# Attention over heads: the head sums of all batches kept and weighted in one step, and another order of row statistics and low parts

## What was changed

Head sums: `difference`, `step_exp`, `running_total` and the tiles `step` and `total` go. GpSimd writes the head sum of each of batches 0 to 5 to a place of its own in `part`, and VectorE puts that of batch 6 there too. Once the final maximum is known and the factors exp(maximum of b - final maximum) are there, one VectorE instruction multiplies the seven sums by their factors, and TensorE adds them to the sum of batch 7 by two matmuls with the identity. The heads of batch 7 are added ahead of the values of batch 3.

Order: GpSimd does the low parts of Wv after the head sums of batches 0 and 1. At the start it does the row statistics of batches 0 to 3, then all low parts of Wq, then the other row statistics. VectorE, TensorE and ScalarE take normalising, turning and copying of x in another order around the projections 2 and 3. The bias of the values is added one batch earlier in the loop over scores, and that of batches 3 to 7 is left to the loop of `divide`.

```diff
@@ -168,6 +168,4 @@
         factor = k.sb(ctx, "a0_factor", [P, NB, P])
-        step = k.sb(ctx, "a0_step", [P, P])
         pairs = k.sb(ctx, "a0_pairs", [P, 2 * D])
-        part = k.sb(ctx, "a0_part", [P, 2, P])
-        total = k.sb(ctx, "a0_total", [P, P])
+        part = k.sb(ctx, "a0_part", [P, NB - 1, P])
         inv = k.sb(ctx, "a0_inv", [P, P])
@@ -189,4 +187,4 @@
             "ctx_high", "ctx_low", "xt_low", "s_ready", "half_max", "max_ready", "max_copied", "shifted", "exp_ready",
-            "step_ready", "step_exp", "sum_ready", "part_ready", "total_ready", "spread_ready", "factor_ready", "probs",
-            "o_ready", "o_copied", "y_ready", "added")}
+            "sum_ready", "part_ready", "part_late", "weighted", "spread_ready", "factor_ready", "probs", "o_ready",
+ "o_copied", "y_ready", "added")}
         block = ctx.enter_context(nc.Block())
@@ -234,9 +232,2 @@
 
-            def difference(b):
-
-                pool.wait_ge(S["max_ready"], b + 1)
-                after_first(pool, S["step_exp"], b - 1)
-                nc.gpsimd.tensor_tensor(step[:, :], runmax[:, b - 1, :], runmax[:, b, :], ALU.subtract)\
-                  .then_inc(S["step_ready"], 1)
-
             def head_sum(b):
@@ -248,29 +239,20 @@
                 link(nc.gpsimd.tensor_tensor(pairs[:, 0:D // 2], pairs[:, 0:D // 2], pairs[:, D // 2:D], ALU.add))
-                out = part[:, 1, :] if b else total[:, :]
-                link(nc.gpsimd.tensor_tensor(out, pairs[:, 0:P], pairs[:, P:2 * P], ALU.add))
-
-            def running_total(b, more):
-
-                pool.wait_ge(S["step_exp"], b)
-                link(nc.gpsimd.tensor_tensor(total[:, :], total[:, :], step[:, :], ALU.mult))
-                nc.gpsimd.tensor_tensor(total[:, :], total[:, :], more, ALU.add).then_inc(S["total_ready"], 1)
-                pool.wait_ge(S["total_ready"], b)
+                nc.gpsimd.tensor_tensor(part[:, b, :], pairs[:, 0:P], pairs[:, P:2 * P], ALU.add)\
+                  .then_inc(S["part_ready"], 1)
+                pool.wait_ge(S["part_ready"], b + 1)
 
             link(nc.gpsimd.memset(k.mhalf[:, :], -0.5))
-            for b in range(NB):
+            for b in range(4):
                 k.row_rstd(pool, link, 0, b)
-                if b == 1:
-                    pool.wait_ge(S["w_high"], 1)
-                for c in ({1: (0,), 2: (1,), 3: (2, 3)}.get(b, ())):
-                    w_low(nc.gpsimd, S["wq_low"], wq_parts, 1, c)
-            pool.wait_ge(S["w_high"], 2)
+            pool.wait_ge(S["w_high"], 1)
             for c in range(C):
-                w_low(nc.gpsimd, S["wv_low"], wkv_parts, 0, c)
+                w_low(nc.gpsimd, S["wq_low"], wq_parts, 1, c)
+            for b in range(4, NB):
+                k.row_rstd(pool, link, 0, b)
             for b in range(NB - 2):
-                if b:
-                    difference(b)
                 head_sum(b)
-                if b:
-                    running_total(b, part[:, 1, :])
-            difference(NB - 2)
+                if b == 1:
+                    pool.wait_ge(S["w_high"], 2)
+                    for c in range(C):
+                        w_low(nc.gpsimd, S["wv_low"], wkv_parts, 0, c)
             pool.wait_ge(S["max_ready"], NB)
@@ -279,7 +261,2 @@
               .then_inc(S["spread_ready"], 1)
-            pool.wait_ge(S["part_ready"], 1)
-            running_total(NB - 2, part[:, 0, :])
-            difference(NB - 1)
-            pool.wait_ge(S["step_exp"], NB - 1)
-            nc.gpsimd.tensor_tensor(total[:, :], total[:, :], step[:, :], ALU.mult).then_inc(S["total_ready"], 1)
             for b in range(NB):
@@ -337,4 +314,7 @@
                 if more is not None:
-                    pe.wait_ge(S["total_ready"], NB - 1)
-                    last = nc.tensor.matmul(ps[:, KQ_BANK + b % 2, 0:P], k.ident[:, :], more[:, :], start=False, stop=True)
+                    pe.wait_ge(S["weighted"], 1)
+                    nc.tensor.matmul(ps[:, KQ_BANK + b % 2, :], k.ident[:, :],
+                                     more[:, 0:C, :].rearrange("p b q -> p (b q)"), start=False, stop=False)
+                    last = nc.tensor.matmul(ps[:, KQ_BANK + b % 2, 0:(NB - 1 - C) * P], k.ident[:, :],
+                                            more[:, C:NB - 1, :].rearrange("p b q -> p (b q)"), start=False, stop=True)
                 last.then_inc(S["sum_ready"], 1)
@@ -372,6 +352,7 @@
             turn_rows(0)
-            for u in (2, 3):
-                project(u, wkv_parts, c_parts[:, :, :, 0:HALF], u)
-                turn_rows(u - 1)
+            turn_rows(1)
+            project(2, wkv_parts, c_parts[:, :, :, 0:HALF], 2)
+            turn_rows(2)
             turn_rows(3)
+            project(3, wkv_parts, c_parts[:, :, :, 0:HALF], 3)
             pe.wait_ge(S["wq_low"], C)
@@ -396,4 +377,4 @@
             add_heads(SUM_ON_PE[0])
+            add_heads(SUM_ON_PE[1], more=part)
             values(3)
-            add_heads(SUM_ON_PE[1], more=total)
             values(4)
@@ -420,6 +401,2 @@
 
-            def step_exp(b):
-                act.wait_ge(S["step_ready"], b)
-                nc.scalar.activation(step[:, :], step[:, :], ACT.Exp, scale=scale).then_inc(S["step_exp"], 1)
-
             def copy_x(b):
@@ -444,8 +421,8 @@
             copy_x(0)
+            copy_x(1)
             w_high(1, wq_parts, 1)
             copy_kq(2, kT, 1, 2, 0)
-            copy_x(1)
-            copy_kq(3, kT, 1, 3, 0)
             copy_x(2)
             copy_x(3)
+            copy_kq(3, kT, 1, 3, 0)
             k.arrived(act, "ctxT1")
@@ -467,7 +444,4 @@
                     nc.scalar.activation(e, e, ACT.Exp, scale=scale).then_inc(S["exp_ready"], 1)
-                if b >= 2:
-                    step_exp(b - 1)
             act.wait_ge(S["spread_ready"], 1)
             nc.scalar.activation(factor[:, :, :], factor[:, :, :], ACT.Exp, scale=scale).then_inc(S["factor_ready"], 1)
-            step_exp(NB - 1)
             for b in range(NB):
@@ -517,3 +491,3 @@
                 nc.vector.tensor_reduce(out, ps[:, KQ_BANK + b % 2, :].rearrange("p (c q) -> p q c", c=C),
-                                        AX.X, ALU.add).then_inc(S["part_ready"], 1)
+                                        AX.X, ALU.add).then_inc(S["part_late"], 1)
 
@@ -542,10 +516,23 @@
                   .then_inc(S["pair_low"], 1)
-            for b in range(NB):
+            def stats(b):
                 k.arrived(dve, f"x{b // 2}")
                 k.row_stats(dve, link, b)
-                if b >= 1:
-                    after_first(dve, k.xt_ready, b - 2)
-                    k.normed(dve, 0, b - 1, k.xn[:, (b - 1) % 2, :]).then_inc(k.xn_ready, 1)
-                if b >= 2:
-                    x_low(b - 2)
+
+            def normalise(b):
+                after_first(dve, k.xt_ready, b - 1)
+                k.normed(dve, 0, b, k.xn[:, b % 2, :]).then_inc(k.xn_ready, 1)
+
+            for b in range(4):
+                stats(b)
+                if b == 2:
+                    normalise(0)
+            normalise(1)
+            x_low(0)
+            normalise(2)
+            x_low(1)
+            normalise(3)
+            for b in range(4, NB):
+                stats(b)
+                x_low(b - 2)
+                normalise(b)
                 if b == 5:
@@ -554,4 +541,2 @@
                       .then_inc(S["ctx_low"], 1)
-            dve.wait_ge(k.xt_ready, NB - 2)
-            k.normed(dve, 0, NB - 1, k.xn[:, (NB - 1) % 2, :]).then_inc(k.xn_ready, 1)
             x_low(NB - 2)
@@ -561,11 +546,12 @@
                 shift(b)
-                if 6 <= b:
-                    add_bias(b - 6)
-            add_bias(2)
-            pe_sum(0, part[:, 0, :])
-            add_bias(3)
+                if 5 <= b:
+                    add_bias(b - 5)
+            pe_sum(0, part[:, NB - 2, :])
+            dve.wait_ge(S["part_ready"], NB - 2)
+            dve.wait_ge(S["part_late"], 1)
+            dve.wait_ge(S["factor_ready"], 1)
+            tt(part[:, :, :], part[:, :, :], factor[:, 0:NB - 1, :], ALU.mult).then_inc(S["weighted"], 1)
             pe_sum(1, inv[:, :])
-            dve.wait_ge(S["part_ready"], 2)
+            dve.wait_ge(S["part_late"], 2)
             link(nc.vector.reciprocal(inv[:, :], inv[:, :]))
-            dve.wait_ge(S["factor_ready"], 1)
             share(0, 1)
@@ -576,4 +562,4 @@
                     share(1, NB)
-                if b < 4:
-                    add_bias(4 + b)
+                if b < 5:
+                    add_bias(3 + b)
                 if b >= 2:
```

More of the change, by code:

```diff
@@ L248, in head_sum @@
                 link(nc.gpsimd.tensor_tensor(pairs[:, 0:D // 2], pairs[:, 0:D // 2], pairs[:, D // 2:D], ALU.add))
-                out = part[:, 1, :] if b else total[:, :]
-                link(nc.gpsimd.tensor_tensor(out, pairs[:, 0:P], pairs[:, P:2 * P], ALU.add))
-            def running_total(b, more):
-                pool.wait_ge(S["step_exp"], b)
```

(30 more changed lines are left out.)

## What the kernel has to compute

```python
# x, ctx: (8, 128, 512); 16 heads of 32 channels
def _L0_xattn_ref(q, v, k, Wq, bq, Wk, bk, Wv, bv, head_num):
    def proj(x, W, bias):
        y = x @ W.T + bias
        return y.reshape(b, s, head_num, hd).transpose(0, 2, 1, 3).reshape(b * head_num, s, hd)
    Q, K, V = proj(q, Wq, bq), proj(k, Wk, bk), proj(v, Wv, bv)
    scores = jnp.einsum('bqd,bkd->bqk', Q, K) / jnp.sqrt(jnp.asarray(hd, jnp.float32))
    attn = jax.nn.softmax(scores, axis=0)      # over all batches and heads
    res = jnp.einsum('bqk,bkd->bqd', attn, V)
    return res.reshape(b, head_num, s, hd).transpose(0, 2, 3, 1).reshape(b, s, hd * head_num)

x = x + _L0_xattn_ref(_layernorm(x, axis=-1), ctx, ctx, ...)
x = x + _L0_ffn_ref(_layernorm(x, axis=-1), ...)
# ... three more attentions and three more feed-forward layers
```

## The kernel as it stood

| | |
|---|---|
| time, median of 3 runs | 1328.69 us (1328.65 to 1328.93) |
| profiled execution: its time, its span | 1328.0 us, 1326.1 us |
| mean granted TensorE clock | 0.956 of full speed |
| TensorE matmul (PE) busy | 1192.5 us, 90% |
| VectorE (DVE) busy | 893.8 us, 67% |
| ScalarE (ACT) busy | 419.5 us, 32% |
| GpSimd (POOL) busy | 494.6 us, 37% |

### Its profile

The page is one execution under the profiler, slowest core; times in us unless marked ns, Lnnn a source line. Parts: engine busy times, 40 slices in busy tenths (PEclk is TensorE's granted clock), DMA queues, the critical chain, the costliest instruction groups (busy, mean ns, idle before and its releaser), DMA issues. The chain is left out here.

```text
span 1326.1 us, 17472 instructions
## 1 busy us (share of the span) xinstructions
PE 1192.5 (90%) x5814; PEld 857.6 (65%) x5814; DVE 893.8 (67%) x1561; ACT 419.5 (32%) x1129; POOL 494.6 (37%) x476
## 2 busy tenths in 40 slices
PE   5968598899999999999999999759999799887876
PEld 4856454678777777877777777536788455443543
DVE  5656754877777777777777777544654669737995
ACT  4342121133232232323223232335232144411553
POOL 3084443543443444344344432102120213353551
PEclk8989899899999999999999999979999989988998
DMA  6000240100101010100101000042000300000001
GB/s 231 1 1 1 94 153 17 55 29 29 33 28 37 24 40 24 32 32 25 39 24 40 24 24 1 1 155 102 0 1 0 123 1 1 1 0 1 1 1 64
DMA packets 22713, 49.23 MB, mean 37 GB/s; under 512 B 4289, under 2 KB 5314, under 8 KB 21250
## 3 DMA queue, kind: packets, MB, share of 16 engines
q1 hardware_dynamic: 22658, 48.53, 11.0%
HBM read 46.42 MB, written 2.10 MB: 37 GB/s over the span
## 5 line engine op out<-in xcount | busy, mean ns | idle before, releaser
L901 POOL TENSOR_TENSOR a_qT<-a_turned 128x512 f32<-128x512 f32 x64 | 81.5, 1273 | 271.6 <-DVE a_turned L1121 271.6
L1060 ACT ACTIVATE a_prob<-ps,a_bias 128x128 f32<-128x128 f32 x256 | 90.5, 366 | 174.6 <-DVE a_bias L1150 174.6
L44 PE MATMUL ps<-a_xT,a_wq 128*128 128x512 f32 x288 | 126.1, 438 | 2.7 <-issue 2.6
L44 PE MATMUL ps<-a_wo,a_oT 128*128 (+1 forms) x256 | 112.5, 440 | 10.7 <-DVE a_oT L56 10.7
L1143 DVE COPY_PREDICATED ps<-a_hidden,a_fill 128x512 f32<-128x512 int32 x64 | 71.7, 1121 | 67.3 <-issue 65.3
L46 PE MATMUL ps<-a_xT,a_wq 128*128 128x512 f32 x288 | 114.9, 399 | 0.0
L45 PE MATMUL ps<-a_xT,a_wq 128*128 128x512 f32 x288 | 114.8, 399 | 0.0
L46 PE MATMUL ps<-a_wo,a_oT 128*128 (+1 forms) x256 | 102.3, 399 | 0.0
L45 PE MATMUL ps<-a_wo,a_oT 128*128 (+1 forms) x256 | 101.3, 396 | 0.0
L127 POOL TENSOR_SCALAR varpe<-meanvar 128x1 f32<-128x1 f32 x64 | 30.1, 470 | 184.8 <-DVE meanvar L122 184.8
L1001 PEld LDWEIGHTS ps<-a_kT,a_qT 128*128 128x128 f32 x512 | 66.3, 192 | 41.3 <-issue 38.6
(11 more groups left out here) (322 smaller groups left out, 2871.6 us busy)
## 6 DMA issues: line engine op xcount, KB each, us to landing
a_piece<-in_a_wq SPq DMA_DIRECT2D x32, 256.0 KB, 2.6
a_piece<-in_a_wo SPq DMA_DIRECT2D x32, 256.0 KB, 3.0
f_whole<-in_f_w SPq DMA_DIRECT2D x6, 1024.0 KB, 5.8
ctxT<-in_ctxT SPq DMA_DIRECT2D x3, 1024.0 KB, 9.0
x<-in_x SPq DMA_DIRECT2D x8, 256.0 KB, 8.4
f_w<-in_f_w SPq DMA_DIRECT2D x2, 1024.0 KB, 7.3
a_wk<-in_a_wk SPq DMA_DIRECT2D x8, 256.0 KB, 2.7
a_wv<-in_a_wv SPq DMA_DIRECT2D x1, 2048.0 KB, 12.2
```

The source lines that it names most:

```text
L44: nc.tensor.matmul(out, weights[HI], moving[HI], start=first, stop=False)
L901: nc.gpsimd.tensor_tensor(dst, turned[:, slot, 0, :], turned[:, slot, 1, :], ALU.add)\
L1060: nc.scalar.activation(prob[:, slot, h, :], ps[:, S_BANK, h * P:(h + 1) * P], ACT.Exp, bias=bias[:, slot, h:h + 1], scale=scale, accum_out ...
```

## On the chip

Faster: a run takes 0.93% less time than it did.

The kernel after takes 1316.07 us (median of 4 runs, 1313.94 to 1317.77), the kernel before in the same comparison 1328.67 us (1326.82 to 1328.93). The ratio is 0.9907, 95% interval 0.9890 to 0.9925: 12.6 us less. The profiled execution has a span of 1315.0 us (1326.1 before) at a mean granted clock of 0.959 (0.956).

A forecast was written before the change was run, and what follows sets the result against it. Engines wait in turn, and TensorE's waits in the loop over scores are what the change acts on: 7.39 - 0.5 + 5.03 + 1.88 = 13.8 us, less 1.3, 1.0 and 0.7, leaves 10.8; predicted 1317.3 us, range 1313.0 to 1321.5.

The forecast's parts named there:

- The wait behind the rescaling step: TensorE's scores of batch 4 waited 7.39 us for ScalarE's copies of Q; without rescaling all but half a us goes.
- GpSimd done earlier: Possible extra beyond the 10.8 us sum: GpSimd finishing earlier could add one us of gain.
- The wait for the bias: Values of batch 2 waited 5.03 us for VectorE's bias of batch 0; added one batch earlier, it goes nearly whole.
- The third wait: TensorE's 1.88 us wait is passed over, as batch 7's heads are now added ahead of those values.
- about 1 us for the weighted sums: Added cost: TensorE waits about 1 us for the weighted sums.
- The added matmuls: Two fp32 matmuls of 512 and 384 columns on TensorE, about 1.6 us in place of a small one; 1.3 subtracted.
- One more bias in the last loop: Added cost of 0.68 us in the last loop, which VectorE bounds.
- The first addition: VectorE's first addition to x, at 134.86 before, follows TensorE's values of batches 3 to 7 and moves to about 123.
- The start: New order, but low parts of Wq still end before Q can start: no gain, no loss, within 1 us.
- The strongest way to the other side: Later low parts of Wv and statistics of batches 4 to 7 hold TensorE up, lowering its clock: about 1332 us.
- what is added or passed over behind them: After the first two waits: 1.88 us passed over, less 1.3 for matmuls, 1.0 for weighted sums, 0.7 for the bias.

## Looking back

### Why the prediction was right

The main cause of the measured outcome is that TensorE's two long waits in the loop over scores went, and with them the lower clock behind each. The wait of 7.39 us ahead of the scores of batch 4 shrank to 0.78 us, and the wait of 5.03 us for the bias of batch 0 vanished. The matmuls at half clock had cost 3.0 us behind the first wait and 1.4 us behind the second. From the first scores to the next block 11.6 us went (116.99 to 105.40), of the 12.6 us measured between the medians. What made the waits go was mostly the order of the work. With nothing but the low parts of Wv and the bias moved, the rescaled total still in place, the kernel took 1315.58 us where before took 1326.75, a ratio of 0.9909 against 0.9907 for the whole change, and that stretch was 9.7 us shorter. With the kept sums alone it took 1323.32 us where before took 1328.0, and the stretch was 4.4 us shorter.

The prediction gave 1317.3 us, 1313.0 to 1321.5; measured 1316.07. Point by point:

- The wait behind the rescaling step, 7.39 less 0.5 us. Right in mechanism and size: 6.62 us went. ScalarE's copies of Q no longer stand behind a step that GpSimd has yet to feed. But the prediction took the removal of the rescaling steps as what ends the wait and GpSimd's lateness as given, and the lateness had a cause a step further up: GpSimd idled 31.12 us, to 69.14 us, for the high parts of Wv, while the exponentials of batches 0 and 1, done by 54.7 and 62.0 us, waited to be summed. With the low parts of Wv moved behind two head sums and all rescaling kept, the wait also became 0.78 us, and the kernel took 1318.2 us against 1326.75. So either edit ends this wait.
- The clock behind the waits. The sum had no term for it. It was worth 4.4 us, of which 2.1 us were lost again to new short waits and slower scores, because VectorE then paced the loop (busy 18.58 of 19.00 us).
- GpSimd done earlier, "could add one" us. This term was mis-sized. With the low parts of Wv put back ahead of the head sums in the finished kernel, GpSimd ended its factors at 106.8 us, the weighting waited 8.75 us, and the stretch was 9.2 us longer; the kernel took 1322.91 us where before took 1326.75, so hardly 4 us were left of the gain. The kept sums need to be begun early, and the prediction had treated that move as a risk, not as a condition.
- The wait for the bias, 5.03 us. Right in mechanism: it went whole. With the bias put back one batch later in the finished kernel the wait was 5.51 us, the matmuls behind it came every 0.43 us instead of every 0.23, and the kernel took 1321.81 us where before took 1326.75, 6.6 us more than the finished kernel by the ratios. The Trainium skill, "TensorE: Matmul & The Clock Gate", Part 1, gives start-to-start distances of 426.7 ns at 1.2 GHz and 215.7 ns at 2.4 GHz for 512 columns; the trace agrees with the first and shows some 228 ns for the second.
- The third wait, 1.88 us, counted as gone, and about 1 us for the weighted sums. Both off, in opposite directions: waits of 1.14 us (for the exponentials of batch 7) and 0.69 us (for a bias) took its place, and TensorE waited nothing for the weighted sums. The added matmuls cost 1.6 us as estimated. From the adding of the heads of batch 6 to the first addition to x it took 1.51 us more, where the sum had 0.4.
- One more bias in the last loop, 0.7 us: from the first addition to x to the next block it took 0.90 us more. The first addition moved to 121.24 us, where about 123 was forecast.
- The start, within 1 us: it took 34.49 us instead of 34.90, and 0.72 us came from the data being there earlier in that execution.
- The strongest way to the other side did not come about. TensorE waited 4.35 us in one piece ahead of the first projection of Q, where before it had waited 0.38, 1.59 and 2.61 us, and the clock from the first matmul to the first scores was 0.90 both times. The low parts of Wv were ready before the values of batch 0 were due.

The total was closer than its terms, and that is luck in part. The first two waits were put at 11.9 us, and with the clock they gave 14.0, 2.1 us more; what is added or passed over behind them was put at a loss of 1.1 us, and it cost 2.4, 1.3 us more.

Behind the first block the profiled kernel after took 1166.2 us and the kernel before 1164.6 us, with the same code. Over the kernels profiled that rest lay between 1162.3 and 1166.2 us, so it is the spread of single executions and no effect of the change.

That the parts don't add is the point to take in. Moving the low parts of Wv took 7.8 us off the stretch, keeping the sums 4.4 us, but both remove the same 6.6 us wait. The kept sums have a price of their own, 2.4 to 3.3 us behind the heads of batch 6, for the two matmuls, the later bias of batch 3 and what waits there. They pay it back only where the rescaled total would be late. With the low parts of Wv moved and the bias left late, it was not: the kernel with the sums kept (and the new start) took 1321.81 us, the one without 1318.2. With both moved, the total that GpSimd finished at 108.4 us was what the reduction at 109.31 waited for, and keeping the sums, with batch 7's heads added earlier, took 1.9 us off the stretch in one pair of executions. The ratios, 0.9909 and 0.9907, don't show that gain. Which of those two gives it wasn't tried apart.

### What to carry to other kernels

When an engine idles long ahead of one instruction whose input is late, look at what stands behind it in its order: here 31 us of idle GpSimd lay ahead of two head sums whose inputs were ready, and filling it (7.8 us of the stretch) was worth more than taking the rescaling out (4.4 us). Before work is removed from a helper engine, ask whether its order or its amount is late, and check that the last result now comes earlier. Count a TensorE wait of some 5 us as the wait plus the matmuls at half clock behind it, here 5 us plus 1.4 to 2.4, and then ask which engine will pace the loop once the wait is gone.

### What the runs showed of the hardware

After waits of 5.02 to 5.51 us TensorE ran at half clock (granted clock 0.50). This lasted 3.2 us in the kernel before (101.74 to 104.9), 4.9 us in the kernel after with the late bias (94.27 to 99.1), and 5.3 and 5.4 us with only the low parts of Wv moved and with only the sums kept. So the price of much the same wait varied by 1 us between executions: the twelve matmuls behind it took 4.45, 5.2, 5.4 and 5.4 us, against 3.0 us at full clock. Behind the wait of 7.39 us the half clock lasted 6.6 us, behind one of only 3.34 us (low parts of Wv and bias moved) 5.6 us. Short waits of 0.4 to 1.1 us one after another, as in the kernel after between 79 and 98 us, left the clock at 1.00. But they are no guarantee: with the late bias the clock fell to 0.58 from 81.50 to 85.30, behind waits of 0.78 and 0.93 us.

GpSimd took 2.35 us for a sum of 1024 columns where VectorE weighted 2048 columns in 2.29 us, a factor of 2.05 per column. The Trainium skill, "GPSIMD Engine Reference", section 3.1, has 4497 ns against 2293 ns for 2048 columns, a factor of 1.96; the trace nearly agrees. So six head sums, 5.16 us each, fill 31 us and must start early. One thing more: adding a constant to one column took GpSimd 2.17 us in the last loop, while VectorE weighted 2048 columns, and 0.21 to 0.44 us elsewhere in the block.
